# The scale and shift of a layer norm's normalise, formed wholly on GpSimd in the routing stage

### Which function is being tuned?

```python
x = x + _L0_gnn_ref(_layernorm(x), W, a, src, dst)     # weighted segment sums over 10,000 edges, divided, elu
x = x + _L0_ffn_ref(_layernorm(x), ...)                # 8 routed experts (top 2) and 2 shared ones

def _layernorm(x, axis=-1, eps=1e-05):
    m = jnp.mean(x, axis=axis, keepdims=True)
    v = jnp.var(x, axis=axis, keepdims=True)
    return (x - m) / jnp.sqrt(v + eps)

# in the ffn
scores = softmax(x @ gate_w + gate_b)
weights, indices = top_k(scores, 2)
shared = (silu(x @ sw1 + sb1) * (x @ sw2 + sb2)) @ sw3 + sb3, mean over 2
routed = the same with the weights of the two chosen experts, weighted and summed
```

### What was edited?

GpSimd computes `shift` itself behind the power, and its last instruction, not VectorE's, raises `norm_ready`. The division by D moves from ScalarE's Square into GpSimd's `var` instruction, which now multiplies and adds; `minus_mean` is the plain mean with its sign turned. `norm` and the semaphore `power_ready` go.

```diff
             def power_of(j, c):
                 pool.wait_ge(S["square_ready"], j * 4 + (c + 1))
                 pool.sem_inc(S["squares_seen"], 1)
-                order.done(pool.tensor_scalar(out=var[:, c % 2:c % 2 + 1], in0=var[:, c % 2:c % 2 + 1],
-                                              scalar1=EPS_LN, scalar2=None, op0=ALU.add))
-                order.wait()
-                pool.tensor_tensor(out=r_std[:, c % 2:c % 2 + 1], in0=var[:, c % 2:c % 2 + 1],
-                                   in1=minus_half[:, 0:1], op=ALU.pow).then_inc(S["power_ready"], 1)
+                u = slice(c % 2, c % 2 + 1)
+                order.done(pool.tensor_scalar(out=var[:, u], in0=var[:, u], scalar1=1.0 / D, scalar2=EPS_LN,
+                                              op0=ALU.mult, op1=ALU.add))
+                order.wait()
+                order.done(pool.tensor_tensor(out=r_std[:, u], in0=var[:, u], in1=minus_half[:, 0:1], op=ALU.pow))
+                order.wait()
+                pool.tensor_tensor(out=shift[:, u], in0=minus_mean[:, u], in1=r_std[:, u], op=ALU.mult
+                                   ).then_inc(S["norm_ready"], 1)
...
             def square_of(j, c):
                 act.wait_ge(S["x1_ready"], j * 4 + (c + 1))
-                act.activation(exp_y[:, :], x1[:, c % 4, :], ACT.Square, scale=D ** -0.5,
+                act.activation(exp_y[:, :], x1[:, c % 4, :], ACT.Square, scale=1.0,
...
-                dve.tensor_scalar(out=minus_mean[:, u:u + 1], in0=x_sum[:, :], scalar1=-(D ** -1.5), scalar2=None,
+                dve.tensor_scalar(out=minus_mean[:, u:u + 1], in0=x_sum[:, :], scalar1=-1.0 / D, scalar2=None,
                                   op0=ALU.mult).then_inc(S["x1_ready"], 1)
-
-            def norm(j, c):
-                u = c % 2
-                dve.wait_ge(S["power_ready"], j * 4 + (c + 1))
-                dve.scalar_tensor_tensor(out=shift[:, u:u + 1], in0=minus_mean[:, u:u + 1], scalar=D ** 0.5,
-                                         in1=r_std[:, u:u + 1], op0=ALU.mult, op1=ALU.mult
-                                         ).then_inc(S["norm_ready"], 1)
...
                     if is_group(j, c, k):
                         part(j + (c - k) // GROUP)
-                if is_tile(j, c + 3, TL):
-                    norm(j, c + 3)
```

More of the change, by code:

```diff
@@ L275, in build @@
             list_begun raw_zero bias_loaded bias_hi bias_ready table_hi table_ready table_saved routed_saved
-            acc_clear inv_ready expy_ready relu_ready x1_ready square_ready power_ready norm_ready xn_ready
+            acc_clear inv_ready expy_ready relu_ready x1_ready square_ready norm_ready xn_ready
             xnt_done xnhi_ready xnlo_ready up_done tanh_ready glu_ready gt_done ghi_ready glo_ready down_done
@@ L708, in _ @@
             with pool.Fori(0, ROUTE_LOOP) as j:
-                order.enter(j, 4 + 3)
+                order.enter(j, 4 * 2 + 3)
                 for v in range(4):
```

### What does the profiler show before the change?

How to read it: one execution, slowest core, us unless ns; L and a number is a source line. 1 busy time by engine, 2 the same in 40 slices (tenths; PEclk the granted TensorE clock), 3 DMA queues, 4 the chain that set the end, 5 groups by cost and what they waited for, 6 DMA issues and landing times.

```text
span 2537.7 us, 51191 instructions
## 1 busy us (share of the span) xinstructions
PE 2311.3 (91%) x14017; PEld 2026.8 (80%) x14018; DVE 1813.5 (71%) x5448; ACT 1101.2 (43%) x1696; POOL 1152.9 (45%) x1329
## 2 busy tenths in 40 slices
PE   3999999999999999936888888888599999999997
PEld 2888888888888888825777777777499999999996
DVE  7666666666666666526899999898477777777775
ACT  3223223222232323226777777777144444444442
POOL 5555555555555555421344444443244444444443
PEclk9999999999999999978999999999799999999998
DMA  5344445555555555547787878787444677776530
GB/s 192 119 135 141 142 131 139 144 150 151 143 141 154 158 153 147 133 138 243 243 248 242 242 242 244 235 244 206 127 77 95 154 157 153 156 156 144 106 62 3
DMA packets 182988, 405.23 MB, mean 160 GB/s; under 512 B 74410, under 2 KB 89454, under 8 KB 182634
## 3 DMA queue, kind: packets, MB, share of 16 engines
q0 software_dynamic: 83248, 206.89, 34.4%
q1 hardware_dynamic: 99706, 197.94, 24.4%
HBM read 249.76 MB, written 227.80 MB: 188 GB/s over the span
## 4 chain that ended last, share of the span: by engine, by line
PE 69%; issue 12%; DVE 11%; DMA 3%; POOL 2%; ACT 1%; DVEq 1%; SPq 0%; POOLq 0%
PE hp L1491 34%; PE pu L1649 11%; PE agg L1509 5%; PE pu L1651 4%; PE tp L1637 4%; DVE x L1165 3%; PE dp L1675 2%; PE tg L1676 2%; PE dp L1676 2%; PE tg L1675 2%; DVE xnT_lo L1196 2%; PE pu L1660 1%; POOL r_std L634 1%; DVE x L1170 1%; DVE glu_t L1188 1%
## 5 line engine op out<-in xcount | busy, mean ns | idle before, releaser
L1491 PE MATMUL hp<-w_hi,aggT_hi 128*128 128x512 f32 x1264 | 404.4, 401 | 0.0
L1649 PE MATMUL pu<-up_hl,x_hi 128*128 x1680 | 401.7, 336 | 0.7 <-DVE h_t L1437 0.7
L1491 PE MATMUL hp<-w_hi,aggT_lo 128*128 128x512 f32 x1264 | 397.3, 395 | 0.0
L1491 PE MATMUL hp<-w_lo,aggT_hi 128*128 128x512 f32 x1264 | 397.1, 395 | 0.0
L1651 PE MATMUL pu<-up_hl,x_lo 128*128 x1680 | 374.2, 223 | 0.0
L1651 PEld LDWEIGHTS pu<-up_hl,x_lo 128*128 128x128 f32 x1680 | 322.8, 192 | 0.0
L1649 PEld LDWEIGHTS pu<-up_hl,x_hi 128*128 128x128 f32 x1680 | 317.3, 189 | 1.2 <-issue 1.1
L752 POOL DMA_INDIRECT out<-sum_t,put x105 | 167.8, 1598 | 285.1 <-DVE w_two L1414 200.6
L1491 PEld LDWEIGHTS hp<-w_lo,aggT_hi 128*128 128x128 f32 x1264 | 237.5, 188 | 57.7
L1491 PEld LDWEIGHTS hp<-w_hi,aggT_lo 128*128 128x128 f32 x1264 | 237.5, 188 | 57.3
L1491 PEld LDWEIGHTS hp<-w_hi,aggT_hi 128*128 128x128 f32 x1264 | 232.1, 189 | 50.1
(11 more groups left out here) (229 smaller groups left out, 5509.5 us busy)
## 6 DMA issues: line engine op xcount, KB each, us to landing
acc<-result SPq DMA_DIRECT2D x79, 520.0 KB, 5.1
x_in<-in_x SPq DMA_DIRECT2D x79, 512.0 KB, 4.1
normed<-xn SPq DMA_DIRECT2D x78, 512.0 KB, 3.7
out<-z_t SPq DMA_DIRECT2D x78, 512.0 KB
up_raw<-in_up SPq DMA_DIRECT2D x38, 136.0 KB, 4.8
src_keys<-in_keys SPq DMA_DIRECT2D x79, 64.0 KB, 3.0
w_raw<-in_w SPq DMA_DIRECT2D x8, 512.0 KB, 10.0
second_d<-first SPq DMA_DIRECT2D x1, 4096.0 KB, 13.1
```

The source lines that it names most:

```text
L1491: mm = pe.matmul(out_ap[:, c0:c1], left, right[:, c0:c1], start=s, stop=e)
L1649: pe.matmul(to, x_hi[:, u, d, :], own, start=d == 0 and i == 0, stop=False, skip_group_check=True)
```

### What were the times without the change?

| what | value |
|---|---|
| time, median of 3 runs | 2539.04 us (2536.61 to 2539.22) |
| profiled execution, its own time | 2539.61 us |
| its span | 2537.7 us |
| routing stage, window 1330 to 1830 us: PE, DVE, ACT, POOL busy in 500 us | 413.70, 420.94, 347.63, 200.12 us |
| window 1480 to 1530 us: PE, DVE, ACT, POOL busy | 44.26, 45.27, 39.34, 20.74 us |
| granted TensorE clock in that window | 1.00 |
| 1450 to 1750 us, L631 POOL `var` | x38, mean 250 ns |
| L634 POOL `r_std` (the power) | x38, mean 573 ns |
| L1180 DVE `shift` | x38, mean 229 ns, idle before it 6.4 us |
| L879 ACT `xn` | x38, mean 1243 ns, idle before it 16.9 us |

### Faster or slower?

About level: a run takes 0.27% less time than it did.

The changed kernel takes 2531.93 us (median of 10 runs, 2528.76 to 2536.24), the kernel before 2538.55 us (10 runs, 2536.61 to 2543.3). The ratio is 0.9973, with a 95% interval of 0.9963 to 0.9983: 6.6 us faster, and by the interval 4.3 to 9.4 us. The profiled execution took 2531.78 us, with a span of 2530.0 us.

What follows compares the result with a forecast made beforehand. VectorE was taken to set the routing stage's pace. Lap gains of 0.06, 0.12, 0.22 and 0 gave 0.40 us a group, 7.9 us over 19.75 groups, less about one: 7 us gained, 2532 us, range 2527 to 2539.

Steps and rivals of the forecast that it cites:

- The main cause: Routing stage: VectorE sets the pace; taking `shift` and its wait for GpSimd's power off it gains 0.40 us a group.
- The classify lap: VectorE's lap with the classify group part: `z_t` moves up behind its predecessor, 1515.80 less 1515.58, gaining 0.22 us.
- The weigh lap: VectorE's lap with the weigh part: removing the 5.9 us idle wait buys nothing, as `z_t` waits for `dp`; counted 0.
- The pick and put_in_list laps: VectorE's laps with these group parts: `z_t` moves up behind its predecessor, gaining 0.12 us in pick, 0.06 in put_in_list.
- the stage's ends: Routing stage: about one microsecond taken off the 7.9 us gain, for groups at its ends and laps where another wait steps in.
- 7.6 us for a tile: Routing stage: the time a tile takes, about 7.6 us, with VectorE busy about 45 of every 50 us.
- The added part: GpSimd: one operation of 0.25 to 0.3 us plus a 0.09 us hop; normalise 0.1 to 0.2 us later, fitting barely.
- The prediction's way to a slower kernel: GpSimd's new operation takes 0.57 us; transposes, xnT_hi and xnT_lo wait 0.15 us in 59 laps: 2541 us; slower: 0.07.

### Why was the prediction right in its time, and where its steps were not?

The time forecast was 2532 us, in a range of 2527 to 2539, with 7 us gained; measured were 2531.93 us and 6.6 us gained. The range also held the kernel before (2538.55 us), so the sum behind the forecast is the better test. It went by laps: a lap is the time on VectorE from one start of `z_t`, its first instruction in a step, to the next, and four laps, named after the part of the group's work in them (pick, classify, weigh, put_in_list), make a group.

**The main cause** was named in part: VectorE sets the pace of the routing stage, and the small `shift` at the end of its step held up `z_t`. The larger part of that was the wait for GpSimd's power, the rest the instruction itself. With the wait put back alone, and `shift` left on GpSimd, the kernel took 2537.5 us, a ratio of 1.0000 to the kernel before. With an instruction of the same form put back alone, not waiting for the power, it took 2534.8 us. In steps, a group goes from 31.50 us to 31.44 by the new arithmetic, to 31.21 when the wait goes too (this step also moves the real `shift` to GpSimd), and to 31.09 without the slot. In this order, of 0.41 us, 0.23 are the wait, 0.12 the slot and 0.06 the shorter `var`. The order matters: put back into the changed kernel the wait cost 0.42 us a group by itself, 0.30 of it in the two laps where it held `z_t` up and 0.12 in the two where the power was already done, so the parts don't add up and 0.23 is the wait's smaller figure.

**The classify lap**, forecast at 0.22 us, gained 0.24. Here the distance from `in_class`, the last instruction of the group part, to `z_t` fell from 0.56 to 0.34 us, as forecast. The wait was at work here too, though it showed as no idle time: with the slot alone put back the distance was 0.41 us. The prediction counted the wait as idle time only in the weigh lap.

**The weigh lap**, forecast at 0, gained 0.11: this step failed. The prediction read that `z_t` waits for TensorE's product `dp` after the wait for the power, and concluded that removing the first wait buys nothing. It is true that the idle time went over to `dp`: 10.6 us in 10 laps after the change, where it was 1.6 us in 8. But the weigh lap ends the kernel's loop, and VectorE's turn of the loop (what its sequencer does before the next pass) came behind the wait for the power, so `z_t` was not yet ready to start when `dp` was done: in the lap read, `dp` ended at 1523.63 us and the loop's turn at 1523.85. `z_t` started 0.22 us after the end of `dp`, and 0.15 now. With the wait put back it was 0.26, and with the slot put back it stayed 0.15, so it is the wait; that the loop's turn carries it is read from the trace and was not tried apart. That explains 0.07 of the 0.11 us; for the rest `dp` itself ended 0.04 us earlier in the lap, and why was not followed up.

**The pick and put_in_list laps**, forecast at 0.12 and 0.06 us, gained 0.04 and 0.02. This is the step that was sized too large. In put_in_list the prediction let `z_t` start where `shift` had started, 0.08 us behind its predecessor. It starts 0.12 us behind it in the lap read, where with `shift` between them it had been 0.14. In pick the end did shrink as forecast, from 0.20 to 0.07 us, but the four MAX8 ahead of it took 0.44 us instead of 0.37, in nearly every lap of the loop, and gave half of that back. Only the changed kernel and the one with GpSimd's chain longer, in which neither a small instruction nor a wait for the power stands between the group part and `z_t`, have 0.44; the four others have 0.37. Why is open; it wasn't tried.

So the sum, 0.40 us a group, met the measured 0.41 by errors that cancelled: 0.12 us too much in two laps, 0.13 too little in the other two. That is luck in the sum, not a sum that was right. The prediction then took about one microsecond off for the stage's ends and for other waits; no run tries that term. Its figure of 7.6 us for a tile is that of the pick and classify laps; the mean of the four is 7.88 us, and the sum does not use it.

**The added part** was forecast at 0.25 to 0.3 us for the operation and 0.09 for the hop from the power to it, with the normalise 0.1 to 0.2 us later. The operation took 0.19 us, and `var` got 0.06 us shorter. Counted from `minus_mean`, the normalise starts 0.04 us later in classify (3.45 us for 3.41) and 0.05 later in pick (3.32 for 3.27). That it fits, but barely, holds, and for a second reason: VectorE itself now comes 0.22 us sooner behind the classify part, so ScalarE's relu, which stands behind the normalise and ended 0.61 us before VectorE's second addition in the weigh lap, ends only 0.34 us before it. With the chain made 0.27 us longer VectorE began to wait for the relu, 0.3 us in about one lap of four, and the kernel took 2536.0 us. The prediction's way to a slower kernel, a new operation so long that three laps of four wait and the kernel takes 2541 us, did not come even then.

### What carries over to other kernels?

Look for a tiny instruction that stands last in the step of the engine that sets the pace and waits for another engine: most of its price can be the wait (here at least 0.23 of a group's 0.41 us, with 0.12 for the slot), even where the profile shows no idle time, and it's removed by letting the engine that makes the last input finish the chain. An idle wait that is followed by a second wait isn't free for that reason alone: if a loop turn or other sequencer work stands between the two (0.57 us here), the first wait can reach past the second, here by 0.07 us. Price such a change lap by lap, from the starts of one instruction, since laps show differences of 0.02 us that the time of the kernel can't.

### What did the runs show of the hardware?

An instruction on 128x1 values on VectorE, put back at the end of each step, is recorded with 0.14 to 0.15 us, but what follows it starts 0.06 to 0.07 us behind its start. The Trainium skill, in "Perfetto Trace Analysis", section "Optimizing Scalar/DVE Operations", puts the overhead of a VectorE instruction on SBUF at about 60 ns of engine time, and the latency in a profile at about twice that. The trace agrees: 0.06 to 0.07 us from start to start, 0.14 to 0.15 us in the record.

In the kernel before, the chain of waits has 0.57 us of sequencer work and issue (1523.28 to 1523.85 us) between VectorE's last instruction of the loop and the first of the next turn.

On GpSimd, a TENSOR_SCALAR on 128x1 values took 0.25 us with one operation (an add) and 0.19 us with two (multiply and add), the same in all five kernels that have two. A multiply of two 128x1 columns took 0.19 us, and a power of the same shape 0.57. A dependent operation on GpSimd started 0.08 to 0.09 us after the end of the one before it.
